# Relation stage of a graph kernel: the row indices of each gather group are copied by GpSimd in its own loop, no longer by ScalarE

## The chip, the cores and the metric

The kernel runs on one core of one Trainium2 chip. The metric is the device time of one execution in microseconds (us); the time before is the median of three runs. A separate execution is recorded by the hardware profiler; its rows are what this document reads. The engines are named as in the profile: PE (TensorE matmul), PEld (its weight load), DVE (VectorE), ACT (ScalarE), POOL (GpSimd), SP (SyncE).

## The reference, cut to what matters

The change lies in the last layer, a relational graph convolution over 200000 edges, 6250 nodes, 64 features and 8 relations; two other layers come before it.

```python
def _L1_gnn_ref(features, weight_r, src, dst, etype):
    N, D = features.shape
    deg = jax.ops.segment_sum(jnp.ones(dst.shape), dst, num_segments=N)
    hw  = jnp.einsum('nd,rdf->rnf', features, weight_r)
    msg = hw[etype, src] / deg[dst][:, None]
    M   = jax.ops.segment_sum(msg, dst, num_segments=N)
    updated = jax.nn.relu(0.2 * features + 0.8 * M)
    return jnp.where((deg > 0)[:, None], updated, features)
```

The table `hw` (one row of 64 values for each node and relation) is in DRAM as `relation_rows`. The edges come sorted by target node, so a tile of 128 successive edges touches a short window of targets.

## The kernel before, in words

The program is a row of stages, each a block in which every engine has its own instruction list; the engines meet only by semaphores that are counted up. The stage `relate` computes the sum over edges in two ways at once, in one loop of 36 iterations (`z.ITERS`).

**The gathered part.** 1152 tiles of 128 edges are summed by gathering their table rows. Eight tiles are a group, four groups an iteration; group k of an iteration uses slot k of the buffers `index` (the eight columns of row numbers) and `rows` (what the gathers bring). POOL issues eight gathers for each group, one for a tile (128 rows of 64 values, L1428), and each tells `rows_in[k]` when it has landed. On PE `sum_group` clears a PSUM bank (L1550), waits for the DVE's one-hot windows (`hot_ready`) and for the eight gathers, and multiplies (L1556); its last matmul counts `used` up by one. `add_window` on DVE (L1469) adds the bank to the sums.

**The dense part.** The other targets are taken 16 at a time (a unit) with a matrix of counts that is made on the fly: DVE makes one-hot matrices (L1448, L1451), PE multiplies them for a pair of targets (`build_pair`, L1527), ACT casts the result from PSUM to SBUF (`copy_pairs`, L1363, 24 in an iteration), and PE multiplies that with the features (L1542, 7 for each pair). A pair bank is one of two, so PE waits for the cast of two pairs before.

**The order on PE** in one iteration: unit 0 (8 pairs), transposes of the units before (L1566), group 0, half of unit 1, group 1, the other half of unit 1, weights (L1573), group 2, unit 2, group 3.

**What sets the order around the change.** POOL gathers group k as soon as `index_ready` says that its row numbers lie in `index[:, k, :]`. They may be overwritten, and the slot of `rows` filled again, when group k of the iteration before has been multiplied. It is ACT that sees to this: in its list, between the casts, stands for each slot a wait for `used` and a copy of eight columns (`next_index`, L1356), which counts `index_ready` up. `used` starts at 2, so the wait for `SLOTS * i + 3 + k` is for group k of iteration i.

The profile's line numbers are those of the code below; after the change the lines of the stage lie 5 to 13 lower (the copy is then L1410, the gathers L1415, the casts L1358).

Of the kernel before, what the change touches and what calls it, by code (L numbers as in the profile page):

```python
# [49 lines left out]
UNIT_PAIRS = UNIT // 2  # L50
# [1242 lines left out]
GATHERS = 8  # L1293
SLOTS = 4
BATCH = 4


def relate(nc, z, m, d, sem):
# [9 lines left out]
    index_ready, hot_ready, used, added = (sem(f"relate_{n}") for n in ("index", "hot", "used", "added"))  # L1308
# [14 lines left out]
    with ExitStack() as ctx:  # L1323
        sb = lambda n, s, t: ctx.enter_context(nc.sbuf_tensor(n, s, t))
        general = general_buffers(nc, z, ctx, "relation")

        index = sb("relate_index", [P, SLOTS, GATHERS], U32)
# [19 lines left out]
        with nc.Block() as block:  # L1347

            @block.scalar
            def _(a):  # L1350
# [3 lines left out]
                with a.Else():  # L1354
                    def next_index(i, k):
                        a.copy(index[:, k, :], m.row_index[:, bass.ds(GATHERS * (SLOTS * i + k), GATHERS)])\  # L1356
                         .then_inc(index_ready, 1)

                    def copy_pairs(i, first, last):
# [18 lines left out]

                    for k in range(SLOTS):
                        next_index(0, k)  # L1380
                    copy_pairs(0, 0, UNIT_PAIRS)
                    with a.Fori(0, z.ITERS) as i:
                        buffer_free(i, 1)
                        copy_pairs(i, UNIT_PAIRS, 2 * UNIT_PAIRS)
                        copy_turned(i)

                        a.wait_ge(used, SLOTS * i + 3)
                        next_index(i + 1, 0)
                        buffer_free(i, 2)
                        copy_pairs(i, 2 * UNIT_PAIRS, 2 * UNIT_PAIRS + BATCH)  # L1390
                        a.wait_ge(used, SLOTS * i + 4)
                        next_index(i + 1, 1)
                        copy_pairs(i, 2 * UNIT_PAIRS + BATCH, 3 * UNIT_PAIRS)
                        place(i)
                        a.wait_ge(used, SLOTS * i + 5)
                        next_index(i + 1, 2)
                        buffer_free(i, 3)
                        copy_pairs(i, 3 * UNIT_PAIRS, 4 * UNIT_PAIRS)
                        a.wait_ge(used, SLOTS * i + 6)
                        next_index(i + 1, 3)  # L1400
                    copy_turned(z.ITERS)
# [15 lines left out]
            def _(g):  # L1417
# [3 lines left out]
                with g.Else():  # L1421
                    table = d.t_table.rearrange("n r f -> (n r) f")
                    with g.Fori(0, z.ITERS) as i:
                        for k in range(SLOTS):
                            g.wait_ge(index_ready, SLOTS * i + (k + 1))
                            g.nop(nofuse=True)
                            for j in range(GATHERS):
                                g.indirect_dma_start(rows[:, k, j, :], None, table,  # L1428
                                                     bass.IndirectOffsetOnAxis(ap=index[:, k, j:j + 1], axis=0)
                                                     ).then_inc(rows_in[k], 16)  # L1430

            @block.vector
            def _(v):
# [10 lines left out]
                with v.Else():  # L1444
# [14 lines left out]
                    def window_hots(i, k):  # L1459
                        v.wait_ge(used, SLOTS * i + (k + 1))  # L1460
                        v.tensor_tensor(hot[:, k % 2, :, :], bcast(m.iota_row[:, 0:WIN], 1, [P, GATHERS, WIN]),
# [3 lines left out]
                    def add_window(i, k):  # L1465
                        v.wait_ge(used, SLOTS * i + (k + 3))
                        v.wait_ge(added, SLOTS * i + (k + 2))
# [49 lines left out]
            def _(t):  # L1517
# [3 lines left out]
                with t.Else():  # L1521
# [54 lines left out]

                    t.sem_inc(used, 2)
                    t.sem_inc(pair_copied, 2)
# [142 lines left out]
```

## Time and profile before

| | us |
|---|---|
| time before, median of 3 runs | 2975.94 |
| lowest and highest run | 2973.54, 2975.98 |
| profiled execution, its span from first to last instruction | 3573.8 |
| of that: before the first gather of the loop | 1425.8 |
| from the first gather to the end of the last | 2088.6 |
| after it | 59.5 |
| POOL busy with the 1152 gathers | 1135.2 |

Of the profiled execution only the span is known, no time around it; it is 597.9 us longer than the median of the runs that were not profiled. A row's "idle before" is time for which the engine stood, with what ended it behind the arrow; "remote" means that the profile has no sender for the event. The stage's loop is the middle part of the table.

### The profile page before, as it was taken

What the parts mean: (1) busy time and instruction counts of PE and PEld (TensorE: products, weight loads), DVE (VectorE), ACT (ScalarE), POOL (GpSimd) and SP (SyncE); (2) the same over time, 40 slices, a digit from 0 to 9 for tenths busy, and PEclk for the clock granted to TensorE, in tenths of its full rate; (3) what the DMA queues carried; (4) which work ended last, traced back from release to release, by engine and by line L of the source; (5) the groups of instructions that cost most, each with busy time, mean ns of one, the idle gap of its engine ahead of it and who ended that gap; (6) DMA issues with size and microseconds to landing.
All of it is one profiled execution on the core that took longest, in us unless ns stands there. A gap on an engine that the chain in (4) does not pass through costs nothing.

```text
span 3573.8 us, 60167 instructions
## 1 busy us (share of the span) xinstructions
PE 2534.9 (71%) x19110; PEld 2005.5 (56%) x19110; DVE 1507.9 (42%) x4347; ACT 1368.3 (38%) x2084; POOL 1232.0 (34%) x1228
## 2 busy tenths in 40 slices
PE   1388888879989968576766666666766676666665
PEld 1255555569979953355555555554545455555554
DVE  6799999961130053232322223232323232323223
ACT  0199999950020012233333333333333333333333
POOL 3500000000000010655555554555555555555551
PEclk9699999999979955688878888888878788878787
DMA  6133333359949903100000010100000000000011
GB/s 176 52 132 134 135 135 135 135 226 362 355 160 361 360 31 124 21 18 18 19 18 19 18 19 17 20 17 19 17 18 18 18 18 18 18 17 19 18 19 24
DMA packets 103885, 308.66 MB, mean 86 GB/s; under 512 B 31206, under 2 KB 52502, under 8 KB 91318
## 3 DMA queue, kind: packets, MB, share of 16 engines
q1 hardware_dynamic: 61738, 265.42, 19.5%
q0 software_dynamic: 39616, 41.16, 5.9%
q10 hardware_dynamic: 2508, 1.80, 0.2%
q8 instruction: 11, 0.18, 0.0%
q14 instruction: 12, 0.10, 0.0%
HBM read 212.74 MB, written 105.65 MB: 89 GB/s over the span
## 4 chain that ended last, share of the span: by engine, by line
another core or an unknown queue 31%; PE 20%; issue 3%; DVE 3%; ACT 2%; DVEq 1%; ACTq 0%
PE general_turn_relation L1542 8%; PE pair_bank L1527 7%; PE window L1556 2%; DVE pair_key_hot L1451 2%; PE general_acc_relation L1573 2%; ACT s L1363 1%; ACT unit_a L1363 1%; PE window L1550 0%; DVE general_place_relation L1475 0%; DVEq L1451 0%; DVE pair_low_hot L1448 0%; DVE s L1512 0%; DVEq L1448 0%; DVE general_sums_relation L1479 0%
## 5 line engine op out<-in xcount | busy, mean ns | idle before, releaser
L1428 POOL DMA_INDIRECT general_hot_relation<-relation_rows,relate_index x1152 | 1135.2, 985 | 1100.6 <-ACT relate_index L1356 781.8
L1527 PE MATMUL pair_bank<-pair_key_hot,pair_low_hot 128*128 128x392 bf16 x1744 | 528.1, 389 | 687.5 <-ACT s L1363 404.7
L1363 ACT CAST unit_a<-pair_bank 128x784 bf16<-128x784 f32 x576 | 460.8, 812 | 434.3 <-remote 209.6
L1448 DVE TENSOR_TENSOR pair_low_hot<-iota_low,pair_low 128x512 bf16<-128x512 bf16 x220 | 95.3, 433 | 1201.9 <-remote 820.5
L1527 PEld LDWEIGHTS pair_bank<-pair_key_hot,pair_low_hot 128*128 128x128 bf16 x1744 | 170.6, 122 | 768.2 <-ACT s L1363 429.0
L1542 PEld LDWEIGHTS general_turn_relation<-parts,unit_a 128*128 128x128 bf16 x3528 | 447.0, 151 | 136.7 <-issue 117.1
L1542 PE MATMUL general_turn_relation<-parts,unit_a 128*128 128x192 bf16 x3528 | 505.0, 295 | 25.3 <-issue 25.0
L606 DVE TENSOR_SCALAR key_hot_buf<-iota_keys,key 128x147 bf16<-128x147 f16 (+2 forms) x2107 | 489.3, 558 | 0.0
L932 PE MATMUL sums<-parts,a_in 128*128 128x193 bf16 x4802 | 425.7, 249 | 33.8 <-DMA a_in<-adjacency 28.4
L1363 ACT CAST s<-pair_bank 128x784 bf16<-128x784 f32 x296 | 237.3, 813 | 541.5 <-remote 460.6
L932 PEld LDWEIGHTS sums<-parts,a_in 128*128 128x128 bf16 x4802 | 417.3, 142 | 42.6 <-DMA a_in<-adjacency 20.0
L1136 POOL DMA_INDIRECT pair_got<-pair_rows,pair_row x14 | 15.8, 1132 | 1111.0 <-SPq L1016 1107.0
L646 PE MATMUL pair<-key_hot_buf,low_hot_buf 128*128 128x392 bf16 (+2 forms) x2352 | 362.7, 288 | 14.8 <-DVE key_hot_buf L606 3.1
L646 PEld LDWEIGHTS pair<-key_hot_buf,low_hot_buf 128*128 128x128 bf16 x2352 | 285.8, 145 | 116.8 <-DVE key_hot_buf L606 71.6
L1451 DVE TENSOR_SCALAR pair_key_hot<-iota_keys,pair_keys 128x784 bf16<-128x784 f16 x880 | 315.3, 420 | 0.0
L684 ACT CAST a_buf<-pair 128x784 bf16<-128x784 f32 x392 | 297.1, 806 | 20.9 <-PE pair L646 20.9
L1556 PE MATMUL window<-general_hot_relation 128*64 128x128 f32 x2304 | 289.7, 279 | 8.6 <-issue 8.6
L1556 PEld LDWEIGHTS window<-general_hot_relation 128*64 128x64 f32 x2304 | 252.1, 138 | 40.1 <-issue 40.1
L629 PE MATMUL degree<-a_buf,ident 128*128 128x392 bf16 x784 | 196.9, 333 | 80.1 <-ACT a_buf L684 79.9
L599 DVE TENSOR_TENSOR low_hot_buf<-iota_low,low 128x1536 bf16<-128x1536 bf16 x196 | 239.6, 1222 | 2.3 <-PEq L622 2.3
L1542 PE MATMUL general_turn_relation<-parts,s 128*128 128x192 bf16 x1764 | 191.3, 248 | 0.0
L1542 PEld LDWEIGHTS general_turn_relation<-parts,s 128*128 128x128 bf16 x1764 | 178.5, 142 | 19.8 <-ACT s L1363 0.6
(220 smaller groups left out, 1722.5 us busy)
## 6 DMA issues: line engine op xcount, KB each, us to landing
a_in<-adjacency SPq DMA_DIRECT2D x98, 1568.0 KB, 8.4
adjacency<-a_buf SPq DMA_DIRECT2D x98, 784.0 KB, 3.3
general_hot_relation<-relation_rows,relate_index POOLq DMA_INDIRECT x1152
relation_rows<-tab SPq DMA_DIRECT2D x7, 1024.0 KB, 4.3
edge_rows<-edge_fields SPq DMA_DIRECT2D x2, 3144.0 KB, 19.0
relation_rows<-tab SPq DMA_DIRECT2D x7, 768.0 KB, 3.5
pair_rows<-edge_fields SPq DMA_DIRECT2D x2, 1796.0 KB
out<-s SPq DMA_DIRECT2D x1, 1536.0 KB
```

What stands on the lines that cost most here:

```text
L599: v.tensor_tensor(low[:, k % 2, :, :], m.iota_low[:, :, :], bcast(m.low[:, bass.ds(z.CT * b + 12 * k, 12)], 1, [P, P, 12]), ALU.is_equal). ...
L606: ins = v.tensor_scalar(keys[:, k % 2, j, lo:hi], m.iota_keys[:, lo:hi], m.key[:, bass.ds(z.CT * b + 12 * k + j, 1)], None, ALU.is_equal)
L629: mm = t.matmul(degree[:, 0:z.KEYS], m.ident16[:, :], a_buf[:, q, c, :], start=False, stop=False)
L646: mm = t.matmul(bank[q % 2][:, c, lo:hi], low[:, at // 12 % 2, :, at % 12], keys[:, at // 12 % 2, at % 12, lo:hi], start=(j == 1), stop=(j ...
L684: a.copy(a_buf[:, q, :, :], bank[q % 2][:, :, 0:z.KEYS]).then_inc(pair_copied, 1)
L932: mm = t.matmul(bank[u][:, 0:cols], a_in[:, u, k::z.NB], m.parts[:, k, :], start=(k == 0), stop=(k == z.NB - 1))
L1363: a.copy(a_buf[p // UNIT_PAIRS % UNITS][:, at:at + z.PKEYS].rearrange("p (c k) -> p c k", c=2), pair_bank[p % 2][:, :, 0:z.KEYS]).then_inc ...
L1428: g.indirect_dma_start(rows[:, k, j, :], None, table, bass.IndirectOffsetOnAxis(ap=index[:, k, j:j + 1], axis=0)).then_inc(rows_in[k], 16)
L1451: ins = v.tensor_scalar(keys[:, n % 2, j, :], m.iota_keys[:, :], m.pair_key[:, bass.ds(at + j, 1)], None, ALU.is_equal)
L1527: mm = t.matmul(pair_bank[p % 2][:, c, 0:z.KEYS], low[:, p // BATCH % 2, :, p % BATCH], keys[:, p // BATCH % 2, p % BATCH, c * z.KEYS:(c + ...
L1542: mm = t.matmul(unit_bank[:, 0:parts_cols], a_buf[u][:, k::z.NB], m.parts[:, k, 0:parts_cols], start=(k == 0), stop=(k == z.NB - 1))
L1556: mm = t.matmul(bank[k % 2][0:z.D, z.STEP * j:z.STEP * j + WIN], rows[:, k, j, :], hot[:, k % 2, j, :], start=False, stop=(j == GATHERS - 1))
```

## The change

In the lists of ACT the function `next_index`, its four calls at the start, and in the loop the four waits for `used` with their calls go. In POOL's loop each group now begins with a wait for `used`, a `nop`, a copy of the eight columns into `index[:, k, :]` that counts `index_ready` up, and then, as before, the wait for `index_ready`, a `nop` and the eight gathers. `used` starts at 4 (`SLOTS`) in place of 2, so that the first four groups pass, and the two waits of DVE for it are two higher: they wait for the same groups as before.

```diff
@@ scalar, before its loop and in it
-                    def next_index(i, k):
-                        a.copy(index[:, k, :], m.row_index[:, bass.ds(GATHERS * (SLOTS * i + k), GATHERS)])\
-                         .then_inc(index_ready, 1)
-
...
-                    for k in range(SLOTS):
-                        next_index(0, k)
                     copy_pairs(0, 0, UNIT_PAIRS)
                     with a.Fori(0, z.ITERS) as i:
                         buffer_free(i, 1)
                         copy_pairs(i, UNIT_PAIRS, 2 * UNIT_PAIRS)
                         copy_turned(i)
-
-                        a.wait_ge(used, SLOTS * i + 3)
-                        next_index(i + 1, 0)
                         buffer_free(i, 2)
-                        copy_pairs(i, 2 * UNIT_PAIRS, 2 * UNIT_PAIRS + BATCH)
-                        a.wait_ge(used, SLOTS * i + 4)
-                        next_index(i + 1, 1)
-                        copy_pairs(i, 2 * UNIT_PAIRS + BATCH, 3 * UNIT_PAIRS)
+                        copy_pairs(i, 2 * UNIT_PAIRS, 3 * UNIT_PAIRS)
                         place(i)
-                        a.wait_ge(used, SLOTS * i + 5)
-                        next_index(i + 1, 2)
                         buffer_free(i, 3)
                         copy_pairs(i, 3 * UNIT_PAIRS, 4 * UNIT_PAIRS)
-                        a.wait_ge(used, SLOTS * i + 6)
-                        next_index(i + 1, 3)
@@ gpsimd
                         for k in range(SLOTS):
+                            g.wait_ge(used, SLOTS * i + (k + 1))
+                            g.nop(nofuse=True)
+                            g.tensor_copy(index[:, k, :], m.row_index[:, bass.ds(GATHERS * (SLOTS * i + k), GATHERS)])\
+                             .then_inc(index_ready, 1)
                             g.wait_ge(index_ready, SLOTS * i + (k + 1))
                             g.nop(nofuse=True)
                             for j in range(GATHERS):
@@ vector
-                        v.wait_ge(used, SLOTS * i + (k + 1))
+                        v.wait_ge(used, SLOTS * i + (k + 3))
...
-                        v.wait_ge(used, SLOTS * i + (k + 3))
+                        v.wait_ge(used, SLOTS * i + (k + 5))
@@ tensor
-                    t.sem_inc(used, 2)
+                    t.sem_inc(used, SLOTS)
```

POOL's list at the start of the loop's body, before: the first of the four groups, to the border of the second (ISA is a wait or a `nop`, `relate_index` in brackets is the semaphore `index_ready`).

```order
L1423 ISA
L1428 DMA general_hot_relation<-relation_rows,relate_index 128x64 [waits relate_index]
L1428 DMA general_hot_relation<-relation_rows,relate_index 128x64 x7
L1425 REGISTER_ALU
L1428 DMA general_hot_relation<-relation_rows,relate_index 128x64 [waits relate_index]
```

The same place after the change.

```order
L1410 ISA [waits relate_used]
L1410 COPY relate_index<-row_index 128x8
L1415 DMA general_hot_relation<-relation_rows,relate_index 128x64 [waits relate_index]
L1415 DMA general_hot_relation<-relation_rows,relate_index 128x64 x7
L1408 REGISTER_ALU
L1410 ISA [waits relate_used]
L1410 COPY relate_index<-row_index 128x8
```

Between the last gather of a group and the first of the next there is now a copy, and the first gather waits for it.

ACT's list behind the copy of the transposed units, before (`relate_used` is the semaphore `used`).

```order
L1372 COPY general_place_relation<-general_acc_relation 64x384 [waits dense_turned]
L1387 ISA
L1356 ISA [waits relate_used]
L1356 COPY relate_index<-row_index 128x8
L1368 REGISTER_ALU
L1361 REGISTER_ALU [waits dense_unit_used]
L1363 CAST unit_a<-pair_bank 128x784 [waits dense_pair_made]
```

The same place after the change.

```order
L1367 COPY general_place_relation<-general_acc_relation 64x384 [waits dense_turned]
L1363 REGISTER_ALU
L1356 REGISTER_ALU [waits dense_unit_used]
L1358 CAST unit_a<-pair_bank 128x784 [waits dense_pair_made]
L1356 REGISTER_ALU
```

The wait for `used` and the copy of the indices are gone from between the casts.

## Rows read from the trace of the kernel before

**Rows 1.** The page: the span, and busy time of the engines (us, share, instructions).

```profile
span 3573.8 us, 60167 instructions
PE 2534.9 (71%) x19110; PEld 2005.5 (56%) x19110; DVE 1507.9 (42%) x4347; ACT 1368.3 (38%) x2084; POOL 1232.0 (34%) x1228
```

**Rows 2.** Busy time by stretch, of the loop alone; PE, PEld, DVE, ACT, POOL, then PE's clock.

```profile
core 0: us, PE busy (x) PEld busy (x) DVE busy (x) ACT busy (x) POOL busy (x), PEclk, DMA share, GB/s
...
1425.80:3514.40 2088.60, 1377.71 (x10112) 1094.46 (x10112) 620.39 (x1464) 723.76 (x1065) 1135.23 (x1152) 0.81 0.10 18
```

**Rows 3.** Line L1428, the gathers: ns least/median/most, and POOL's idle time before them.

```profile
L1428 POOL DMA_INDIRECT general_hot_relation<-relation_rows,relate_index x1152: 938/944/2812, 1425.9 to 3513.3; - x192
...
  ACT relate_index L1356: 781.8, 106
  issue: 318.8, 1046
```

**Rows 4.** The page's groups: busy us, mean ns | idle before, releaser.

```profile
L1428 POOL DMA_INDIRECT general_hot_relation<-relation_rows,relate_index x1152 | 1135.2, 985 | 1100.6 <-ACT relate_index L1356 781.8
...
L1556 PE MATMUL window<-general_hot_relation 128*64 128x128 f32 x2304 | 289.7, 279 | 8.6 <-issue 8.6
```

**Rows 5.** Timeline: start us, us, instruction, [idle before]; PE and ACT in one stall.

```profile
2027.25 1.33 PE L1542 MATMUL general_turn_relation<-parts,unit_a 128*128 128x192 bf16 x7
...
2034.93 1.53 ACT L1363 CAST s<-pair_bank 128x784 bf16<-128x784 f32 x2 [8.38 <-remote]
...
2035.80 0.84 PE L1527 MATMUL pair_bank<-pair_key_hot,pair_low_hot 128*128 128x392 bf16 x2 [7.22 <-ACT s L1363]
```

**Rows 6.** Waits over the whole span: us in total, times, longest us.

```profile
ACT s L1363 <- remote: 460.6, 85, 9.1
```

**Rows 7.** Timeline of PE in the last iteration, after the last gather.

```profile
3528.62 0.49 PE L1527 MATMUL pair_bank<-pair_key_hot,pair_low_hot 128*128 128x392 bf16 x2
...
3529.55 0.49 PE L1527 MATMUL pair_bank<-pair_key_hot,pair_low_hot 128*128 128x392 bf16 x2
3529.97 1.61 PE L1573 MATMUL general_acc_relation<-general_place_relation,w 64*64 64x48 f32 x16
3531.51 0.47 PE L1550 MATMUL window<-zeros 1*64 1x156 f32 x2
...
3533.81 0.52 PE L1527 MATMUL pair_bank<-pair_key_hot,pair_low_hot 128*128 128x392 bf16 x2
...
3540.74 0.47 PE L1550 MATMUL window<-zeros 1*64 1x156 f32 x2
```

**Rows 8.** Timeline of POOL across the border of two groups whose indices lay ready.

```profile
2018.66 0.94 POOL L1428 DMA_INDIRECT general_hot_relation<-relation_rows,relate_index  x1 [0.31 <-issue]
2019.91 0.94 POOL L1428 DMA_INDIRECT general_hot_relation<-relation_rows,relate_index  x1 [0.30 <-issue]
```

**Rows 9.** Timeline: an index copy of ACT and the gather that waited for it, twice.

```profile
2042.78 0.20 ACT L1356 COPY relate_index<-row_index 128x8 uint32 x1 [1.58 <-PE window L1556]
...
2043.74 1.59 POOL L1428 DMA_INDIRECT general_hot_relation<-relation_rows,relate_index  x1 [11.66 <-ACT relate_index L1356]
...
2055.69 0.81 ACT L1363 CAST unit_a<-pair_bank 128x784 bf16<-128x784 f32 x1 [2.10 <-remote]
2056.40 0.47 ACT L1372 COPY general_place_relation<-general_acc_relation 64x384 f32<-64x384 f32 x1
2056.77 0.20 ACT L1356 COPY relate_index<-row_index 128x8 uint32 x1
...
2057.75 0.94 POOL L1428 DMA_INDIRECT general_hot_relation<-relation_rows,relate_index  x1 [3.67 <-ACT relate_index L1356]
```

**Rows 10.** Timeline of POOL in earlier stages: a gather with an IOTA behind it; a small IOTA.

```profile
1276.63 0.91 POOL L1136 DMA_INDIRECT pair_got<-pair_rows,pair_row  x1 [0.30 <-issue]
1277.54 0.91 POOL L1139 IOTA pair_offset<- 128x896 f32 x1
...
5.95 0.17 POOL L312 IOTA group_no<- 49x16 f32 x1
```

**Rows 11.** DVE's lines L1461, L1451 and L1448: ns least/median/most.

```profile
L1461 DVE TENSOR_TENSOR general_hot_relation<-iota_row,in_window x144: 1204/1215/1227, 1440.5 to 3527.2; 128x1024 f32<-128x1024 f32 x144
...
L1451 DVE TENSOR_SCALAR pair_key_hot<-iota_keys,pair_keys x880: 403/418/649, 1430.5 to 3542.3; 128x784 bf16<-128x784 f16 x176
...
L1448 DVE TENSOR_TENSOR pair_low_hot<-iota_low,pair_low x220: 353/426/493, 1430.2 to 3541.0; 128x512 bf16<-128x512 bf16 x110
```

## The prediction

> **What bounds the kernel now.** I read the page first, then the loop's stretch, then the gathers' line, and then asked whether what they show can hold in a run without the profiler. The profiled span is 3573.8 us [rows 1], 597.9 us (20%) more than the median of 2975.94: some wait in the trace is not there when time is taken, and the trace's own bound may be the wrong one.
>
> Taken at its word the trace says that PE bounds the loop. The stretch from the first gather to the end of the last is 2088.6 us, 58.0 for each of the 36 iterations, with PE busy for 1377.7 and POOL for 1135.2 [rows 2]. POOL stood idle for 781.8 us behind ACT's index copies [rows 3], and the matmuls that use the gathered rows never waited for them: all of their 8.6 us of idle time is "issue" [rows 4].
>
> But look at how PE waits. Its seven matmuls end by the record at 2028.58 (2027.25 and 1.33); ACT's next cast, which needs only a pair that PE had made before those seven, begins at 2034.93 after 8.38 us of waiting for an event without a sender, and PE goes on at 2035.80 [rows 5]. So PE's results are told late, by some 6 us, and PE then waits for the cast. Such waits before this one line sum to 460.6 us in 85 cases [rows 6], of the order of the 598 us by which the profile is too long. I take the late signals as a cost of the recording.
>
> What would the loop be without them? **PE**, from a piece of the last iteration that runs without such stalls and at full clock [rows 7]: a pair with its seven matmuls 0.93 us (3528.62 to 3529.55), a group 2.30 (3531.51 to 3533.81), the weights 1.54 (3529.97 to 3531.51). 24 x 0.93 + 4 x 2.30 + 1.54 = 33.1 us, with the transposes under 34. **POOL**: a gather is 0.985 us busy in the mean [rows 4], and 0.305 us lie between two (318.8 / 1046 [rows 3]), also at the border of two groups if the indices are there [rows 8]: 32 x 1.29 = 41.3 us for an iteration. So without late signals POOL, not PE, is the longest, by 7 us.
>
> The total tells which it is. POOL's first gather begins at 1425.9 [rows 3]; 36 x 41.3 = 1487 us follow; after the last gather PE has the last group and what comes behind it, 3540.74 [rows 7] to 3573.8 = 33 us. Sum 2946 us, 30 us (1.0%) under the median; landing of the last rows and a few us around the span are not in it. With PE's 34 us the loop would be 1224 us and the whole some 2680. The median of 2976 fits gathers back to back, and leaves 0.8 us an iteration, at most, for POOL to wait.
>
> **The change part by part.**
>
> *ACT's copies go.* 144 in the loop of 0.20 us each, 29 us of ACT's 724 [rows 2, 9]. Worth nothing: ACT stands before them (1.58 us in one case [rows 9]) and has the next cast only when PE has made another pair; with 24 casts of 0.81 us its work is some 20 us an iteration against POOL's 41. The cover is that slack of 20 us. If ACT were the bound, the gain would be 29 us.
>
> *The wait for `used` moves from ACT to POOL.* Behind it on POOL stand the eight gathers of that group and all later ones; PE waits for those. With gathers back to back it costs nothing: POOL comes to a slot again one iteration (41 us) after it began to fill it; the fill is 10.3 us, PE's group 2.3, and PE works through groups faster than POOL brings them. The slot has been free for over 20 us by then. For the same reason ACT's copy, in ACT's place between the casts, was in time, and taking ACT out of the chain gives nothing.
>
> *POOL copies itself: this is the cost.* Before, POOL went from the last gather of a group to the first of the next in 0.305 us, since all that a gather needs before it starts could be done while its predecessor ran. Now a copy lies between, and the gather's wait is for that copy, so nothing of the gather's start can be done ahead. What a start costs then is in the trace where POOL waited for ACT's copy: copy ends 2042.98, gather begins 2043.74, 0.76 us; copy ends 2056.97, gather 2057.75, 0.78 us [rows 9]. I take 0.77. The copy itself: POOL has no operation of this shape in the trace. Nearest are ACT's copy of the same 128x8 (0.20 us) [rows 9] and POOL's IOTA of 16 columns, 0.17 us [rows 10]; I take 0.20, as it has to read. To get from a gather to another operation took nothing: 1276.63 + 0.91 = 1277.54, where the IOTA begins [rows 10]; I take 0.03 for the wait ahead of it. So a border costs 0.03 + 0.20 + 0.77 = 1.00 us in place of 0.305: 0.70 us more, 144 times, **100 us**, all on POOL's chain. Lower end: copy 0.10 us, nothing ahead, 0.87 - 0.305 = 0.57 us, 81 us. Upper end: 0.305 us ahead of the copy as between two gathers, and a copy of 0.35: 1.43 - 0.305 = 1.12 us, 161 us. Below zero it cannot be where POOL bounds: it only gets more to do.
>
> One thing may lie on top. DVE is at work for 15 us an iteration with four operations of 1.215 us, 24 of 0.418 and six of 0.426 [rows 11], and the copy may have to wait for one. If it must always let the one under way end, the mean wait is (4 x 1.215² + 24 x 0.418² + 6 x 0.426²) / (2 x 41.3) = 0.14 us, 20 us in all; no row shows whether it must, so I leave it in the range. The Trainium skill (SBUF — State Buffer, Who interferes with whom) speaks against the change here: a DVE instruction with two inputs in SBUF keeps a GpSimd instruction that reads SBUF waiting, and the other way round, while one that only writes is let be. By that rule the copy would be held up where the IOTA was not, and the time would be 3096 us; no row of before has such a copy beside DVE.
>
> *DVE's and PE's numbers.* `used` starts two higher and DVE waits for two more: the same events, no cost.
>
> **The sum.** The rows give 2946 us before and 2946 + 100 after. Since the 30 us not accounted for are the same on both sides, I put the 100 us on the median: **3076 us**, 3.4% more.
>
> **The rivals.**
>
> *Gathers are off the path (no change).* If the trace is right that PE never waits for rows [rows 4], the 100 us fall into POOL's 781.8 us of idle time [rows 3], and ACT's 29 us were hidden: 2976 us, within 5. It needs a loop of 42 us that PE sets, though its work is under 34; late signals of some 8 us an iteration that are real, and gathers that without the profiler are clearly faster than 1.29 us. For it: the profile as it stands, and POOL's 0.305 us gaps may be partly recording. Against it: the fit to 1%. Chance 0.14.
>
> *Both near the bound (a smaller loss).* If the 0.8 us an iteration that the sum lacks are waits of POOL, or if PE's clock (0.81 in the loop [rows 2]) makes PE's 34 us nearly 42, a part of the 2.8 us an iteration is taken by that slack: 36 x (2.8 - 0.8) = 72 us at the near end, 20 at the far one: 2996 to 3048. Chance 0.12, slower all the same.
>
> *The way of a slot through ACT is what is waited for (faster).* Then POOL's next group starts when ACT gets to its copy, which for slot 0 stands behind a cast and the copy of the transposed units: begun at 2055.69, index copy begun 2056.77 [rows 9], up to 1.1 us that POOL would not wait for if it looked at `used` itself. 36 x 1.1 = 40 us less, 2936 us. It decides if POOL, when not profiled, still finds its indices missing at most borders, and PE waits for the rows that come late. Against it: with 20 us of margin for each slot there is nothing to wait for, and PE in the trace waits for no rows. Chance 0.08.
>
> *The forecast*: 0.66, with 3040 to 3140 as its own spread.
>
> **How the numbers follow.** The range must hold 8 in 10: 2970 to 3145 takes in the forecast with nearly all of its bounds (above it lies the far upper end, 3137, with DVE's 20 us on top), the smaller loss and the case without change; what is left out is the faster case and a little above, some 1 in 10. Faster by over 0.2% 0.08, within 0.2% (6 us, about what a measurement can tell from no change) 0.14, slower 0.78.
>
> **What would show it.** The changed kernel's profile should have 144 copies of about 0.2 us on POOL, each with a first gather some 0.77 us behind its end, so a border of about 1.0 us where nothing is waited for. Its span should differ little from 3574 us (within 2%), since late signals hide POOL's loss there just as they hide its bound; POOL's idle time should go to "PE window" in place of ACT. So the time is lost in the runs and not in the profile. I am wrong if the border stays near 0.3 us, if the copy takes several tenths more than 0.35, or if runs stay at 2976 while the border is 1.0 us, for then the gathers had slack.

## The result, and the profile after

The changed kernel takes **3075.99 us** (median of 4 runs, 3069.74 to 3079.24) beside 2975.96 us of the kernel before (4 runs, 2973.54 to 2978.81): 1.0343 times as long, with an interval of 1.0328 to 1.0358. The forecast was 3076 us, slower.

The page of the changed kernel: span, and busy time of the engines (us, share, instructions). It answers to [rows 1].

```profile
span 3075.5 us, 60163 instructions
...
PE 2444.1 (79%) x19110; PEld 2009.4 (65%) x19110; DVE 1513.2 (49%) x4347; ACT 1356.9 (44%) x1936; POOL 1283.6 (42%) x1372
```

Here span and run time agree (3075.5 and 3077.4 us for this execution). In the profile of the kernel before that stands ahead of the prediction the span was 598 us above the runs' median. So the same unchanged kernel was profiled once more, as the first experiment (below): its span is 2970.0 us with a run time of 2971.95. The profile shown ahead of the prediction was of one execution that was disturbed, and after is compared with the second profile of before in what follows.

The chain that ended last, by engine, in the changed kernel and then in the second profile of before:

```profile
POOL 20%; PE 18%; issue 13%; DMA 1%; DVE 1%; POOLq 0%; ACT 0%; DVEq 0%; ACTq 0%
...
POOL 35%; issue 13%; PE 3%; DMA 0%; DVE 0%; POOLq 0%; DVEq 0%; ACT 0%; ACTq 0%
```

POOL leads both, and "issue" (13%) is to a large part the time between gathers in which POOL waited for nothing that the profile shows. That PE has 18% after the change I don't read as a sign that PE bounds: the chain goes over to PE where a gather is put down as released by PE, and the gaps before those gathers (17, below) are no longer than any other. POOL's two lines in the loop, L1410 (the copy, new) and L1415 (the gathers, L1428 before): ns least/median/most of one, then what POOL's idle time before them waited for (us, times). The gathers' part answers to [rows 3].

```profile
L1410 POOL COPY relate_index<-row_index x144: 194/199/399, 1418.8 to 3030.5; 128x8 uint32 x144
...
L1415 POOL DMA_INDIRECT general_hot_relation<-relation_rows,relate_index x1152: 938/944/3460, 1419.9 to 3040.5; - x192
its engine sat idle before it (us, times) until:
  issue: 319.3, 991
  POOL relate_index L1410: 111.7, 144
  PE window L1543: 5.2, 17
...
DMA to landing us min/median/max: 2.3/2.5/4.9
```

All 144 first gathers of a group now wait for POOL's own copy, 111.7 / 144 = 0.776 us each, and PE is waited for in 17 cases of 0.30 us, which is the length of the ordinary gap between two gathers. One border of two groups on POOL's timeline (start us, us, instruction, [idle before]):

```profile
2029.41 0.94 POOL L1415 DMA_INDIRECT general_hot_relation<-relation_rows,relate_index  x1 [0.30 <-issue]
2030.36 0.19 POOL L1410 COPY relate_index<-row_index 128x8 uint32 x1
2031.33 0.97 POOL L1415 DMA_INDIRECT general_hot_relation<-relation_rows,relate_index  x1 [0.77 <-POOL relate_index L1410]
```

The last gather of the group ends at 2030.35, the copy follows at once and ends at 2030.55, the next gather begins 0.78 us behind it, 0.98 us after its predecessor's end. In [rows 8] the same border is 0.31 us. PE a little later on the same timeline, with the matmuls that use a group's rows (L1543, L1556 before):

```profile
2031.91 3.65 PE L1543 MATMUL window<-general_hot_relation 128*64 128x128 f32 x16 [4.83 <-issue]
```

PE has been idle for 4.83 us when it goes on with the rows of a group. The row names no releaser, but the time fits the rows' arrival: the group's last gather began at 2029.41, and a gather's rows land 2.5 us behind its start in the median, so at 2031.9. PE has slack, POOL has none.

**Where the 100 us are.** POOL's time in the loop by lines, in after and in the second profile of before (busy us, mean ns of one | idle before, releasers). First after:

```profile
L1415 POOL DMA_INDIRECT general_hot_relation<-relation_rows,relate_index x1152 | 1154.1, 1002 | 436.2 <-issue 319.3 <-POOL relate_index L1410 111.7 <-PE window L1543 5.2
L1410 POOL COPY relate_index<-row_index 128x8 uint32 x144 | 31.9, 221 | 139.3 <-PEq L1564 138.7
```

and before, taken again:

```profile
L1428 POOL DMA_INDIRECT general_hot_relation<-relation_rows,relate_index x1152 | 1170.5, 1016 | 489.9 <-issue 349.8 <-ACT relate_index L1356 140.1
```

(The 138.7 and nearly all of the 140.1 us are the wait for the loop's beginning.) The borders: copies 31.9, the gathers' starts behind them 111.7, less the 144 gaps of 0.305 that stood there, 43.9: **+99.7 us**. The gaps inside the groups: 319.3 + 5.2 = 324.5 us against 349.8 - 43.9 = 305.9: +18.6. The gathers themselves: 1154.1 against 1170.5: -16.4. Together +101.9 us, and the loop by its stretch is 1622.9 us against 1521.4, +101.5 us. The two small terms, which nearly cancel, come up again in the last section.

### The profile page after: what moved, and what is told of

Read it like the earlier page. It is cut to its first block, busy times and chain, and to the rows that moved or that the text cites. A ratio compares the mean times of both kernels' runs of the same rounds, so it can differ in the third digit from the quotient of the medians.

```text
span 3075.5 us, 60163 instructions
## 1 busy us (share of the span) xinstructions
PE 2444.1 (79%) x19110; PEld 2009.4 (65%) x19110; DVE 1513.2 (49%) x4347; ACT 1356.9 (44%) x1936; POOL 1283.6 (42%) x1372
## 4 chain that ended last, share of the span: by engine, by line
POOL 20%; PE 18%; issue 13%; DMA 1%; DVE 1%; POOLq 0%; ACT 0%; DVEq 0%; ACTq 0%
POOL general_hot_relation L1415 20%; PE window L1543 7%; PE general_turn_relation L1529 5%; PE pair_bank L1514 4%; DMA general_hot_relation<-relation_rows,relate_index 1%; PE general_acc_relation L1560 1%; PE window L1537 1%; POOL relate_index L1410 1%; DVE s L1499 0%; DVE general_sums_relation L1466 0%; POOLq L1410 0%; ACT s L1358 0%; DVE s L1494 0%; DVE pair_key_hot L1438 0%; POOLq L1406 0%
## 5 line engine op out<-in xcount | busy, mean ns | idle before, releaser
L1415 POOL DMA_INDIRECT general_hot_relation<-relation_rows,relate_index x1152 | 1154.1, 1002 | 436.2 <-issue 319.3
L1358 ACT CAST unit_a<-pair_bank 128x784 bf16<-128x784 f32 x576 | 467.7, 812 | 564.1 <-PE pair_bank L1514 513.7
L1543 PE MATMUL window<-general_hot_relation 128*64 128x128 f32 x2304 | 395.0, 344 | 301.6 <-issue 269.7
L1543 PEld LDWEIGHTS window<-general_hot_relation 128*64 128x64 f32 x2304 | 353.6, 179 | 337.5 <-issue 337.5
L1514 PE MATMUL pair_bank<-pair_key_hot,pair_low_hot 128*128 128x392 bf16 x1744 | 455.1, 344 | 19.7 <-DVE pair_key_hot L1438 12.8
L932 PEld LDWEIGHTS sums<-parts,a_in 128*128 128x128 bf16 x4802 | 418.7, 142 | 48.3 <-DMA a_in<-adjacency 19.9
L606 DVE TENSOR_SCALAR key_hot_buf<-iota_keys,key 128x147 bf16<-128x147 f16 (+2 forms) x2107 | 443.4, 323 | 0.0
L1529 PEld LDWEIGHTS general_turn_relation<-parts,unit_a 128*128 128x128 bf16 x3528 | 370.7, 143 | 52.8 <-issue 17.5
L1529 PE MATMUL general_turn_relation<-parts,unit_a 128*128 128x192 bf16 x3528 | 397.1, 254 | 0.0
L646 PE MATMUL pair<-key_hot_buf,low_hot_buf 128*128 128x392 bf16 (+2 forms) x2352 | 362.7, 288 | 15.3 <-DVE key_hot_buf L606 6.1
L1456 DVE TENSOR_TENSOR general_sums_relation<-window,general_sums_relation 64x156 f32 x144 | 44.8, 311 | 556.9 <-PE window L1543 556.0
L1438 DVE TENSOR_SCALAR pair_key_hot<-iota_keys,pair_keys 128x784 bf16<-128x784 f16 x880 | 318.7, 424 | 0.0
L1435 DVE TENSOR_TENSOR pair_low_hot<-iota_low,pair_low 128x512 bf16<-128x512 bf16 x220 | 94.2, 428 | 423.7 <-PE pair_bank L1514 423.7
L599 DVE TENSOR_TENSOR low_hot_buf<-iota_low,low 128x1536 bf16<-128x1536 bf16 x196 | 193.8, 989 | 2.3 <-PEq L622 2.3
```

The lines of the kernel that those rows point to most:

```text
L599: v.tensor_tensor(low[:, k % 2, :, :], m.iota_low[:, :, :], bcast(m.low[:, bass.ds(z.CT * b + 12 * k, 12)], 1, [P, P, 12]), ALU.is_equal). ...
L606: ins = v.tensor_scalar(keys[:, k % 2, j, lo:hi], m.iota_keys[:, lo:hi], m.key[:, bass.ds(z.CT * b + 12 * k + j, 1)], None, ALU.is_equal)
L646: mm = t.matmul(bank[q % 2][:, c, lo:hi], low[:, at // 12 % 2, :, at % 12], keys[:, at // 12 % 2, at % 12, lo:hi], start=(j == 1), stop=(j ...
L932: mm = t.matmul(bank[u][:, 0:cols], a_in[:, u, k::z.NB], m.parts[:, k, :], start=(k == 0), stop=(k == z.NB - 1))
L1358: a.copy(a_buf[p // UNIT_PAIRS % UNITS][:, at:at + z.PKEYS].rearrange("p (c k) -> p c k", c=2), pair_bank[p % 2][:, :, 0:z.KEYS]).then_inc ...
L1415: g.indirect_dma_start(rows[:, k, j, :], None, table, bass.IndirectOffsetOnAxis(ap=index[:, k, j:j + 1], axis=0)).then_inc(rows_in[k], 16)
```

## The experiments

**1. The kernel before, once more.** No edit. It asks whether the late signals of [rows 5, 6] belong to every profiled execution.

> The kernel before, unchanged, profiled once more. Theory (POOL's gathers bound the loop, the late PE signals of the first profile belong to that one execution): a span of 2965 to 2985 us, iterations of 41 to 42.5 us, POOL's borders near 0.31 us, waits of PE's window matmuls for rows, and hardly any idle time of POOL behind the index copies. Rival (the late signals come with every profile of this kernel, or the gathers have slack): a span near 3574 us and about 780 us of POOL's idle time behind the index copies again.

One run, 2971.95 us. Its page, and the busy time of the loop's stretch (PE, PEld, DVE, ACT, POOL, PE's clock, DMA share, GB/s), which answers to [rows 2]:

```profile
span 2970.0 us, 60167 instructions
...
1413.80:2935.20 1521.40, 1276.68 (x10278) 1087.56 (x10279) 637.68 (x1491) 753.42 (x1084) 1170.52 (x1152) 0.90 0.14 25
```

and line L1428, against [rows 3]:

```profile
L1428 POOL DMA_INDIRECT general_hot_relation<-relation_rows,relate_index x1152: 940/945/2805, 1413.9 to 2934.1; - x192
its engine sat idle before it (us, times) until:
  issue: 349.8, 1148
  ACT relate_index L1356: 140.1, 4
```

The stalls are gone, with the profiler on: no wait of ACT for an event without a sender is left of the 460.6 us of [rows 6], and POOL's 781.8 us behind ACT's copies have become 140.1, of which 139.2 is the one wait at the loop's start. The loop is 1521.4 / 36 = 42.3 us an iteration, gathers back to back. ACT has its copies done early, for it stands waiting before them for PE's group of the iteration before. The list of waits (us in total, times, longest us):

```profile
ACT relate_index L1356 <- PE window L1556: 589.8, 144, 8.9
```

None of the nine other profiles has such waits either. So the profile's stalls were neither the kernel's nor the recording's, but that one execution's. Why PE's signals came late in it stays open.

**2. No copies.** The loop of after without its copies; POOL copies one group of indices per slot before the loop, and every iteration gathers those rows (so the right rows of later iterations are left out). The wait for `used` stays on POOL.

```diff
+g.tensor_copy(index[...], m.row_index[:, 0:SLOTS * GATHERS]).then_inc(index_ready, 1)
+g.wait_ge(index_ready, 1)
...
 with g.Fori(0, z.ITERS) as i:
     for k in range(SLOTS):
         g.wait_ge(used, SLOTS * i + (k + 1))
         g.nop(nofuse=True)
-        g.tensor_copy(index[:, k, :], ...).then_inc(index_ready, 1)
-        g.wait_ge(index_ready, SLOTS * i + (k + 1))
-        g.nop(nofuse=True)
```

> The changed kernel without the copies in the loop: POOL still waits for used before each group and ACT still has no copies, but the indices are copied once before the loop, so the rows gathered are those of the first 32 tiles over and over (part of the computation is left out). Theory (the copy and the wait for it are the whole loss, the wait for used and ACT's relief are worth nothing): borders of 0.31 us and 2965 to 2985 us, the time of before. Rival A (POOL's wait for used costs something): borders well over 0.31 us and a time between 2990 and 3076 us. Rival B (ACT's relief brings something that the copy hides): under 2965 us.

2971.64 us (10 runs) beside 2973.52: 0.9993 (0.9983 to 1.0003). POOL's idle time before the gathers:

```profile
L1415 POOL DMA_INDIRECT general_hot_relation<-relation_rows,relate_index x1152 | 1169.9, 1016 | 351.7 <-issue 346.7
```

The border is back to 0.305 us and the whole loss is gone. All of it hangs on the copy and on the wait for it; ACT without copies and POOL with the wait for `used` are worth nothing.

**3. The wait alone.** The kernel before, with POOL also waiting for `used`; ACT's copies stay. (`used` starts at four in place of two, and the waits of ACT and DVE for it are two higher.)

```diff
 for k in range(SLOTS):
+    g.wait_ge(used, SLOTS * i + (k + 1))
+    g.nop(nofuse=True)
     g.wait_ge(index_ready, SLOTS * i + (k + 1))
...
-t.sem_inc(used, 2)
+t.sem_inc(used, SLOTS)
```

> The kernel before with one addition: POOL itself waits for used ahead of its wait for the indices; ACT copies the indices as before. Theory: the wait has long been met, 2965 to 2985 us, borders of 0.31 us. Rival (a wait between two groups keeps the next gather from being made ready): borders near 0.77 us and 3030 to 3050 us.

2968.13 us (10 runs): 0.9983 (0.9972 to 0.9993). A second wait ahead of the gathers that is long fulfilled costs nothing. With experiment 2 this takes the wait out of the account from both sides.

**4. The copy one group ahead.** After, but POOL copies the indices of the *next* group before this group's gathers, so that no gather waits for a copy just issued. The same 144 copies on the same engine.

```diff
+g.tensor_copy(index[:, 0, :], m.row_index[:, 0:GATHERS]).then_inc(index_ready, 1)
 with g.Fori(0, z.ITERS) as i:
     for k in range(SLOTS):
-        g.wait_ge(used, SLOTS * i + (k + 1))
+        g.wait_ge(used, SLOTS * i + (k + 2))
-        g.tensor_copy(index[:, k, :], m.row_index[:, bass.ds(GATHERS * (SLOTS * i + k), GATHERS)])\
+        g.tensor_copy(index[:, (k + 1) % SLOTS, :],
+                      m.row_index[:, bass.ds(GATHERS * (SLOTS * i + k + 1), GATHERS)])\
          .then_inc(index_ready, 1)
         g.wait_ge(index_ready, SLOTS * i + (k + 1))
```

> The changed kernel, but POOL copies the indices of the next group ahead of this group's gathers, so that no gather waits for a copy just made. Theory (0.47 us of the 0.70 us are the gather's start that cannot be made ready ahead, 0.23 us are the copy): a border of about 0.53 us and 36 x 4 x 0.23 = 33 us over before, 3000 to 3015 us. Rival (any other operation between two gathers makes the next one start anew): a border of 1.0 us and 3076 us as in the changed kernel.

2979.06 us (10 runs): 1.0023 (1.0011 to 1.0035), under my 3000 to 3015 and far from the rival's 3076. A border on POOL's timeline:

```profile
2007.97 0.94 POOL L1417 DMA_INDIRECT general_hot_relation<-relation_rows,relate_index  x1 [0.30 <-issue]
2008.91 0.20 POOL L1411 COPY relate_index<-row_index 128x8 uint32 x1
2009.28 0.97 POOL L1417 DMA_INDIRECT general_hot_relation<-relation_rows,relate_index  x1 [0.16 <-POOL relate_index L1411]
```

The copy is as long as in after (0.20 us), but the gather begins 0.17 us behind it in place of 0.78. The border is 0.37 us (0.376 in the mean); the copy lies almost wholly in the time that a gather's start takes anyway. So the loss of after is **not the copy's work by itself but the order copy, wait, gather**: while something that the gather needs is still to come, its start is not made ahead. How the 0.78 us divide between the telling of the copy's end and the gather's own start, no run separates. Of the 100 us some 6 remain when that dependence is moved one group ahead; the borders cost 10 us, and the gathers happen to be 6 us shorter than in the second profile of before (1164.6 against 1170.5 us).

**5. Half the gathers.** The kernel before with four gathers a group in place of eight (PE uses each gathered tile twice; half of the rows are left out). It asks what the loop would be if POOL did not bound it.

```diff
-for j in range(GATHERS):
+for j in range(0, GATHERS, 2):
     g.indirect_dma_start(rows[:, k, j, :], ...)
...
-t.wait_ge(rows_in[k], 16 * GATHERS * i + 16 * GATHERS)
+t.wait_ge(rows_in[k], 8 * GATHERS * i + 8 * GATHERS)
...
-mm = t.matmul(bank[...], rows[:, k, j, :], ...)
+mm = t.matmul(bank[...], rows[:, k, j // 2 * 2, :], ...)
```

> The kernel before with every second gather left out: four in a group, each used for two of PE's eight matmuls (so the sums are of the wrong rows; part of the gathering is left out). PE's, DVE's and ACT's work is the same. Theory (gathers back to back set the loop; PE needs 34 to 37 us an iteration): POOL needs about 21 us an iteration, PE becomes the bound, about 36 us an iteration, 2700 to 2780 us. Rival (PE, with its waits and its clock, is as near the bound as POOL): under 60 us of gain, 2915 us or more.

One run, 2619.2 us: 354 us less than before, more than I had expected. The loop's stretch:

```profile
1414.00:2582.00 1168.00, 1155.56 (x10275) 992.96 (x10276) 631.54 (x1490) 753.87 (x1088) 604.84 (x576) 0.99 0.09 16
```

1168 / 36 = 32.4 us an iteration, PE busy for 99% of it at a granted clock of 0.99. That is PE's own time, near the 33 to 34 us of the prediction. It stands some 10 us an iteration under POOL's 42.3. With all the gathers the granted clock is 0.90 (experiment 1), and PE is still busy for no more than 1276.7 / 36 = 35.5 us: POOL alone bounds, and has no slack that could have taken the loss.

**6. A second copy at each border.** After, with one more copy of the same indices into a spare buffer ahead of the copy that is used.

```diff
 g.nop(nofuse=True)
+g.tensor_copy(spare[:, k, :], m.row_index[:, bass.ds(GATHERS * (SLOTS * i + k), GATHERS)])
 g.tensor_copy(index[:, k, :], m.row_index[:, bass.ds(GATHERS * (SLOTS * i + k), GATHERS)])\
```

> The changed kernel with a second copy of the same shape ahead of the first, into a buffer that nothing reads. Theory (everything between two groups stands on the path that sets the end): borders of 1.18 us and 144 x 0.20 = 29 us over the changed kernel, 3095 to 3115 us. Rival (the copy runs beside the start of what follows, as it did where it was made a group ahead): the border stays at 0.98 us, 3065 to 3085 us.

3114.35 us (3109.31 to 3120.79, 4 runs): 1.0480 (1.0448 to 1.0511), 38 us over after (41 us by the two ratios to before). A border:

```profile
2003.81 0.20 POOL L1411 COPY spare_index<-row_index 128x8 uint32 x1
2003.95 0.19 POOL L1412 COPY relate_index<-row_index 128x8 uint32 x1
2004.91 0.97 POOL L1417 DMA_INDIRECT general_hot_relation<-relation_rows,relate_index  x1 [0.77 <-POOL relate_index L1412]
```

The second copy begins 0.14 us behind the first here, and the 0.77 us behind the last one stay. Over all 143 borders between groups of the timeline the mean is 1.200 us, against 1.000 in after: 29 us, as the theory had it. It is more than the 0.14 of this border because some copies last longer beside DVE (see the copy beside DVE, in the next section). The profile puts another 14.8 us into gathers that last longer (1168.9 in place of 1154.1 us in all), which the theory did not have. What is put ahead of the copy that a gather waits for counts in the time, while experiment 4's copy counted for almost nothing.

**7 to 9. What the sum lacked.** The prediction's sum was 30 us short of the median, and I had allowed POOL to wait for 0.8 us an iteration. In the second profile of before POOL waits for nothing, but its gathers are longer: 1.016 us in the mean for a median of 0.945. Some last nearly twice as long: of the 70 over 1.5 us, 69 begin while DVE is at work on its window one-hots (L1461). POOL's gathers in a piece of that loop, and DVE's operation in the same piece:

```profile
1557.08 1.88 POOL L1428 DMA_INDIRECT general_hot_relation<-relation_rows,relate_index  x1 [0.30 <-issue]
1559.27 0.94 POOL L1428 DMA_INDIRECT general_hot_relation<-relation_rows,relate_index  x1 [0.30 <-issue]
...
1556.94 1.21 DVE L1461 TENSOR_TENSOR general_hot_relation<-iota_row,in_window 128x1024 f32<-128x1024 f32 x1
```

The first gather shown begins 0.14 us behind the start of the operation and lasts 0.94 us too long; it ends 0.81 us behind the operation's end (1558.15). In all, the gathers take 1170.5 - 1152 x 0.945 = 82 us more than the median.

The timeline tells where: 66.0 us fall on gathers that begin during L1461, 15.3 and 1.3 us on those that begin during DVE's other one-hots, L1451 and L1448. 260 gathers are held up so (100 of the 137 that begin during L1461, 150 of 221 during L1451, 10 of 14 during L1448), and 258 of them end 0.80 to 0.83 us behind the operation's end. Of the 58 that begin during DVE's reduction (L1475) none is.

The Trainium skill (SBUF — State Buffer, Who interferes with whom) has a DVE instruction with two inputs in SBUF contend with a GpSimd instruction that reads SBUF; L1461 has two such inputs, and the gather reads its indices there. The next three runs ask what in DVE's work does it.

*7, one input.* The kernel before, the one-hots of a window made by eight operations with a single tensor input.

```diff
-v.tensor_tensor(hot[:, k % 2, :, :], bcast(m.iota_row[...], ...), bcast(m.in_window[...], ...),
-                ALU.is_equal).then_inc(hot_ready, 1)
+for j in range(GATHERS):
+    ins = v.tensor_scalar(hot[:, k % 2, j, :], m.iota_row[:, 0:WIN],
+                          m.in_window[:, bass.ds(GATHERS * (SLOTS * i + k) + j, 1)], None, ALU.is_equal)
+ins.then_inc(hot_ready, 1)
```

> The kernel before with the window one-hots made by eight DVE operations with one input in SBUF and a column as scalar, in place of one with two inputs of 128x1024 f32. Theory (a gather that starts beside that two-input operation is held up until it ends: some 72 gathers of 1.6 to 2.0 us, some 60 us in all): the long gathers go, 2905 to 2930 us. Rival A (the one-input operation keeps GpSimd out as well): gathers are as long as before or longer, 2960 to 3010 us. Rival B (the long gathers have another cause): 2965 to 2985 us.

2981.10 us (10 runs): 1.0031 (1.0015 to 1.0047). I had expected the long gathers to go. They stay. By lines, the gathers and the new operation:

```profile
L1428 POOL DMA_INDIRECT general_hot_relation<-relation_rows,relate_index x1152 | 1174.2, 1019 | 489.9 <-issue 346.8
...
L1462 DVE TENSOR_SCALAR general_hot_relation<-iota_row,in_window 128x128 f32<-128x128 f32 x1152 | 237.6, 287 | 11.3 <-issue 11.3
```

That the operation has two tensor inputs is not what decides; L1451, which has one, holds gathers in the kernel before as well. (By the same section of the Trainium skill an operation with one input can contend too, in a mode that uses both of DVE's port pairs; no run here shows in which mode these ran.)

*8, shorter operations.* The one operation of 128x1024 cut into four of 128x256, two inputs each.

```diff
-v.tensor_tensor(hot[:, k % 2, :, :], ...).then_inc(hot_ready, 1)
+for j in range(0, GATHERS, 2):
+    ins = v.tensor_tensor(hot[:, k % 2, j:j + 2, :], ...)
+ins.then_inc(hot_ready, 1)
```

> The kernel before with the two-input operation on the window one-hots cut into four of 128x256. Theory (a gather is held up to the end of the DVE operation that is under way when it starts): the hold-up falls from up to 1.0 us to up to 0.3 us, 2930 to 2950 us. Rival (it is held up until DVE has done the whole row of such operations): gathers of 1.6 to 2.0 us as before, 2965 to 2990 us.

2981.68 us (9 runs): 1.0035 (1.0020 to 1.0050).

```profile
L1428 POOL DMA_INDIRECT general_hot_relation<-relation_rows,relate_index x1152 | 1178.3, 1023 | 489.9 <-issue 347.7
...
L1462 DVE TENSOR_TENSOR general_hot_relation<-iota_row,in_window 128x256 f32<-128x256 f32 x576 | 201.8, 413 | 5.9 <-issue 5.9
```

Four short operations in a row hold a gather as one long one does:

```profile
1440.70 1.41 DVE L1462 TENSOR_TENSOR general_hot_relation<-iota_row,in_window 128x256 f32<-128x256 f32 x4
...
1441.01 1.92 POOL L1428 DMA_INDIRECT general_hot_relation<-relation_rows,relate_index  x1 [0.30 <-issue]
```

The row ends at 1442.11, the gather at 1442.93. So it is with all 72 gathers that begin during a row of four: each ends 0.8 us behind the last of them, and not behind the first. Where the rows of two groups follow each other, eight operations, a gather is held for only 0.16 us in the mean (75 gathers); why stays open.

*9, no operation.* The window one-hots are made twice ahead of the loop and never again; DVE keeps its waits and its signals (the one-hots of all later windows are left out).

```diff
 def window_hots(i, k):
     v.wait_ge(used, SLOTS * i + (k + 1))
-    v.tensor_tensor(hot[:, k % 2, :, :], ..., ALU.is_equal).then_inc(hot_ready, 1)
+    v.sem_inc(hot_ready, 1)
...
-t.wait_ge(hot_ready, SLOTS * i + (k + 1))
+t.wait_ge(hot_ready, SLOTS * i + (k + 3))
```

> The kernel before with the window one-hots made only twice, ahead of the loop, and used for all groups (the sums are then of wrong windows; this part of DVE's work is left out); DVE keeps its waits and signals. Theory (gathers that meet this DVE operation are held up, some 60 us in the loop, and these are the most of the 0.8 us an iteration by which the forecast's sum lay below the median): no gathers of 1.6 to 2.0 us, their mean 0.96 to 0.98 us in place of 1.016, 2905 to 2935 us. Rival (the long gathers are due to POOL or the DMA engines, or DVE's next work holds up as much): 2960 to 2985 us.

2914.99 us (2912.92 to 2918.16, 4 runs) beside 2971.06: 0.9815 (0.9798 to 0.9831), 56 us less, within what was expected.

```profile
L1428 POOL DMA_INDIRECT general_hot_relation<-relation_rows,relate_index x1152 | 1113.4, 967 | 489.9 <-issue 349.2 <-ACT relate_index L1356 140.7
```

The gathers take 1170.5 - 1113.4 = 57.1 us less, the gaps between them are the same (349.2 us against 349.8), and the time falls by the 56 us. So this DVE work costs the loop some 57 us, all of it through gathers that it holds up. Of the remaining 1113.4 - 1152 x 0.945 = 25 us, 19.9 fall on gathers that begin during L1451 and 4.7 on those during L1448, which this run leaves as they are. What in these operations decides stays open; neither of the two other forms of the window one-hots avoids it.

## Why the prediction was right

**The bound.** "POOL, not PE, is the longest" held, as did reading it from the total rather than from the trace's stalls: the second profile of before has POOL back to back, and experiment 5 puts PE at 32.4 us an iteration where the prediction had 33 to 34. That the late signals were "a cost of the recording" was **wrong**: the next recording had none. The step that rested on it (they are not in a timed run) stood; the step drawn from it for the changed kernel failed: its span was to stay within 2% of 3574 us and POOL's idle time to go to "PE window". The span is 3075.5 us and that idle time 5.2 us.

**ACT's copies, and the wait for `used`: nothing.** Right. Experiment 3 shows it for the wait (0.9983), and experiment 2 for both together (0.9993): there ACT's copies are gone and POOL has the wait.

**The border.** The three terms were 0.03 + 0.20 + 0.77 us. Measured: the copy follows the gather at once (0.003 us in the mean, so the term of 0.03 isn't there), takes 0.199 us in the median (0.221 in the mean), and the next gather starts 0.776 us behind it. The sum was +100 us; the borders give +99.7 and the medians differ by 100.0. The term that carried it came from the two places in [rows 9] where a gather waited for ACT's copy; it is the same behind POOL's own. That the agreement is this close is partly luck: the two small terms in the loop, +18.6 and -16.4 us, which the prediction had not, happen to cancel.

**What the sum says of the copy.** I added the copy's 0.20 us as if it were POOL's work that counted. Experiment 4 shows the same copy at a cost of 0.07 us a border when no gather waits for it, and 6 us in the time. In the changed kernel the 0.20 counts because the wait stands behind it, as experiment 6 shows for a second copy.

**The copy beside DVE**, up to 20 us in the range. The row that the prediction missed is there now: a copy that begins during one of DVE's one-hot operations is held until its end. In after, 38 of the 143 copies inside the loop begin during L1451 or L1448 (L1438 and L1435 there), and each ends 0.04 us behind that operation. The one copy of experiment 6 that begins during a window one-hot lasts 0.91 us:

```profile
1439.05 1.21 DVE L1450 TENSOR_TENSOR general_hot_relation<-iota_row,in_window 128x1024 f32<-128x1024 f32 x1
...
1439.40 0.91 POOL L1411 COPY spare_index<-row_index 128x8 uint32 x1
```

The loss is small all the same: the copies of after take 31.9 - 144 x 0.199 = 3.2 us more than at the median's length, and the longest is 0.399 us. The estimate of 20 us was too high because it spread the copies evenly over DVE's work, while 102 of the 143 begin when no DVE operation is under way, and because it let the copy's own 0.20 us come on top of the operation, while they pass beside it. By the Trainium skill's rule (SBUF — State Buffer, Who interferes with whom), as the prediction gives it, only the operations with two inputs count, so its time should have been lower than 3096 us: (4 x 1.215² + 6 x 0.426²) / (2 x 41.3) = 0.085 us, 12 us in all, an estimate of 3088. That the runs are at 3076 doesn't speak against the rule: the copy of experiment 6 agrees with it. (The prediction's "15 us an iteration" of DVE's work is 17.4 us by its own three terms; nothing rests on it.)

**The 30 us that the sum lacked.** This term was mis-sized and its reading was wrong: not a wait of POOL, but the gather's length. The 0.985 us came from [rows 4], of the disturbed execution, where gathers that begin during DVE's one-hots lose 48.0 us in all; in the second profile they lose 82.6, and the mean is 1.016. 1152 x 0.031 = 36 us. Against them stands that the loop begins 12 us earlier there (1413.8 against 1425.9 us). With 32 x (1.016 + 0.305) = 42.3 us an iteration the sum gives the measured loop, 1521 us. So the slack of 0.8 us on which the rival of a smaller loss rested did not exist; nor did PE come near the 42 us of its other condition (35.5 us at a clock of 0.90, experiment 5).

**The rivals.** *Gathers off the path* fell with experiment 5 and with after itself. *The way through ACT* fell with experiments 1 and 2: the indices were there before POOL asked for them, and without ACT's copies nothing was gained.

## What to carry to other kernels

A gather that waits for something produced just ahead of it begins 0.78 us behind it here, in place of 0.31 us behind the gather before, with ACT as the producer [rows 9] or POOL itself: let the producer be done well ahead of the gather, on another engine as in the kernel before, or on the same one a whole group ahead (experiment 4). On the engine that bounds a loop, count the waits that its next instruction cannot be prepared across, not only the busy time added. Where a profile's span and the runs' times disagree by more than a few us, take another profile before costing anything from its durations.

## What the runs showed of the hardware that I had not expected

- **A small copy ahead of a gather that waits for nothing is almost free**: 0.20 us of work lengthens the border from 0.305 to 0.37 us (experiment 4).
- **Gathers and copies on POOL are held up by DVE's one-hots.** Gathers lose 82 of 1170.5 us in the ordinary profile of before; the window one-hots alone account for 57 us, and with one input or in four pieces no less is lost (experiments 7 to 9). A held gather ends some 0.82 us behind the end of the DVE operation, a held copy 0.04 us.
- **A pause of 1.85 us inside a group**, between its first and its second gather, once in every three iterations, 11 times in after, about 135 us apart. It is in the profile of after and, as often, of experiment 6. In experiment 5 there are five, of 1.71 to 2.07 us and at the same place, there behind a gather that had waited for ACT's copy. The other profiles have none. One of them on POOL's timeline of after:

```profile
2119.24 0.20 POOL L1410 COPY relate_index<-row_index 128x8 uint32 x1
2120.21 0.96 POOL L1415 DMA_INDIRECT general_hot_relation<-relation_rows,relate_index  x1 [0.77 <-POOL relate_index L1410]
2123.03 0.94 POOL L1415 DMA_INDIRECT general_hot_relation<-relation_rows,relate_index  x1 [1.86 <-issue]
```

  11 x (1.855 - 0.305) = 17 us, nearly the whole +18.6 us inside the groups. It comes only behind a gather that waited for its indices, but not behind each, and in the disturbed profile 106 gathers waited so [rows 3] without one; its cause stays open. Against it the gathers of after were 16.4 us shorter in all than those of before: beside DVE's one-hots they lost 64.0 us in place of 82.6.
- **One execution of the kernel before ran with PE's signals told some 6 us late** and took 3573.8 us by its profile, the next 2970.0 us. Nothing in the runs shows why.
